# FFN outputs of four tiles finished by ScalarE and GpSimd, boundary tile numbers kept in registers, and new instruction orders

**Profile.** The page is one execution under the profiler, slowest core; times in us unless marked ns, Lnnn a source line. Parts: engine busy times, 40 slices in busy tenths (PEclk is TensorE's granted clock), DMA queues, the critical chain, the costliest instruction groups (busy, mean ns, idle before and its releaser), DMA issues.

```text
span 45.6 us, 1031 instructions
## 1 busy us (share of the span) xinstructions
PE 37.1 (81%) x277; PEld 32.0 (70%) x277; DVE 34.8 (76%) x177; ACT 24.5 (54%) x68; POOL 24.7 (54%) x41
## 2 busy tenths in 40 slices
PE   0998979999999739999999999999999983563000
PEld 0996969999977618999989999987899641121000
DVE  2419997769999999789999894947697999994000
ACT  0068531233530767989378893796589678820000
POOL 4999400378877887924700060004628679887730
PEclk9999999999999999999999999999999999999755
DMA  0359980003488465480199000000020202202220
GB/s 0 69 114 372 404 307 9 0 0 115 115 239 318 140 147 205 153 286 22 66 352 354 32 7 0 14 0 0 0 111 4 119 4 115 115 0 115 115 86 29
DMA packets 2837, 5.31 MB, mean 116 GB/s; under 512 B 592, under 2 KB 848, under 8 KB 2832
## 3 DMA queue, kind: packets, MB, share of 16 engines
q1 hardware_dynamic: 1584, 2.50, 15.6%
q0 software_dynamic: 672, 1.84, 12.1%
q10 hardware_dynamic: 576, 0.92, 5.7%
HBM read 2.36 MB, written 1.05 MB: 75 GB/s over the span
## 4 chain that ended last, share of the span: by engine, by line
PE 51%; DVE 18%; POOL 8%; issue 6%; DMA 6%; ACT 4%; DVEq 2%
PE ps_h L1049 22%; PE ps_y L1059 19%; POOL out L300 6%; DMA xs<-in_x 6%; PE ps_xt L1012 4%; DVE xs L545 3%; PE ps_y L976 3%; DVE res L607 2%; DVE z_max L564 2%; DVE gu L524 2%; DVE st L505 2%; DVE x L556 1%; DVEq L545 1%; POOL r L296 1%; ACT z_square L388 1%
## 5 line engine op out<-in xcount | busy, mean ns | idle before, releaser
L283 POOL DMA_INDIRECT xs<-in_x,token_of x7 | 7.0, 999 | 5.3 <-DVE token_of L720 3.7
L366 ACT ACTIVATE silu<-ps_h 128x256 f32<-128x256 f32 x14 | 5.3, 380 | 6.9 <-PE ps_h L1049 6.9
L300 POOL DMA_INDIRECT out<-res,token_of x7 | 7.0, 996 | 3.2 <-DVE res L607 1.9
L296 POOL TENSOR_TENSOR r<-square_sum,minus_half 128x1 f32<-128x1 f32 (+1 forms) x6 | 3.6, 607 | 9.3 <-ACT z_square L388 9.3
L1049 PE MATMUL ps_h<-xn_t,ctx_t 128*128 128x128 f32 (+1 forms) x56 | 7.4, 279 | 0.2 <-ACT xn_t L360 0.2
L1059 PE MATMUL ps_y<-tile_w,gu 128*128 128x256 f32 x28 | 7.4, 388 | 0.0
L1049 PE MATMUL ps_h<-xn_t,tile_w 128*128 128x128 f32 x56 | 7.1, 276 | 0.3 <-ACT xn_t L354 0.3
L1049 PEld LDWEIGHTS ps_h<-xn_t,ctx_t 128*128 128x128 f32 x56 | 7.0, 192 | 0.5 <-issue 0.4
L1049 PEld LDWEIGHTS ps_h<-xn_t,tile_w 128*128 128x128 f32 x56 | 6.7, 192 | 0.6 <-issue 0.5
L524 DVE TENSOR_TENSOR gu<-ps_h,silu 128x256 f32<-128x256 f32 x14 | 5.8, 417 | 1.6 <-ACT silu L366 1.4
L1059 PE MATMUL ps_y<-ctx_t,gu 128*128 128x256 f32 x28 | 6.9, 384 | 0.0
(11 more groups left out here) (137 smaller groups left out, 60.8 us busy)
## 6 DMA issues: line engine op xcount, KB each, us to landing
tile_w<-ctx_t SPq DMA_DIRECT2D x7, 256.0 KB, 2.4
ctx_t<-in_ctx ACTq DMA_DIRECT2D x2, 256.0 KB, 4.7
ctx_t<-in_ctx SPq DMA_DIRECT2D x2, 256.0 KB, 4.5
w_nat<-in_L_ffn_weight ACTq DMA_DIRECT2D x1, 256.0 KB, 5.2
xs<-in_x ACTq DMA_DIRECT2D x1, 128.0 KB, 2.6
out<-res SPq DMA_DIRECT2D x1, 128.0 KB, 2.0
xs<-in_x,token_of POOLq DMA_INDIRECT x7, 3.2
out<-res,token_of POOLq DMA_INDIRECT x7, 2.4
```

Source lines behind the costliest of these rows:

```text
L283: G.indirect_dma_start(out=xs[:, t, :], out_offset=None, in_=x_rows, in_offset=bass.IndirectOffsetOnAxis(ap=token_of[:, t - 1:t], axis=0), ...
L296: G.tensor_tensor(r2[:, a:b], square_sum[:, a:b], minus_half[:, 0:b - a], ALU.pow).then_inc(r2_ready, 1)
L300: G.indirect_dma_start(out=out_rows, out_offset=bass.IndirectOffsetOnAxis(ap=token_of[:, t - 1:t], axis=0), in_=res[:, t, :], in_offset=No ...
L366: A.activation(silu[:, i, :], ps_h[i % 2][:, 0:F], ACT.Silu).then_inc(silu_ready, 1)
```

**Starting point.**

| what | before |
|---|---|
| median of 3 runs (lowest to highest) | 47.75 us (47.72 to 47.97) |
| profiled execution, its own time | 47.38 us |
| its span | 45.6 us |
| granted TensorE clock, mean share of full speed | 0.969 |
| TensorE matmul busy | 37.1 us (81%) |
| VectorE busy | 34.8 us (76%) |
| ScalarE busy | 24.5 us (54%) |
| GpSimd busy | 24.7 us (54%) |
| chain that ended last, by engine | TensorE 51%, VectorE 18%, GpSimd 8% |
| finishing a tile on VectorE (L607) | 478 ns, 6 of one form |
| scatter of a tile on GpSimd (L300) | 996 ns, 7 times |

**Task.**

```python
def _L0_xattn_ref(hidden_states, token_ids, Wg, Wu, Wd):       # all three are ctx_2048
    expert_ids = jnp.minimum(tid // tokens_per_expert, E - 1)
    out = jnp.zeros_like(hidden_states)
    for e in range(E):
        g = jax.nn.silu(jnp.einsum('bsd,fd->bsf', hidden_states, Wg[e]))
        u = jnp.einsum('bsd,fd->bsf', hidden_states, Wu[e])
        y = jnp.einsum('bsf,df->bsd', g * u, Wd[e])
        out = jnp.where((expert_ids == e)[..., None], y, out)
    return out
def _L0_ffn_ref(x, weight):
    alpha = jnp.maximum(jnp.mean(jnp.abs(weight)), EPS)
    w_q = ste_quantize(weight, alpha, -1.0, 1.0)
    beta = jnp.maximum(jnp.max(jnp.abs(x), axis=-1, keepdims=True) / 127.0, EPS)
    x_q = ste_quantize(x, beta, -127.0, 127.0)
    return jnp.einsum('bsi,oi->bso', x_q, w_q) * alpha * beta
...
    x = x + _L0_xattn_ref(_layernorm(x, axis=-1), itok_BxS_13_99985, ctx_2048, ctx_2048, ctx_2048)
    x = x + _L0_ffn_ref(_layernorm(x, axis=-1), L0_ffn_weight)
```

**Change tried.** The boundary tile numbers are packed in another form, decoded once and put into VectorE's registers when they are loaded, so each boundary add uses a finished number. For tiles 0 to 3 ScalarE scales the FFN output from PSUM into a buffer, and GpSimd adds the tile's rows to it; tiles 4 to 7 stay with one VectorE pass. Two repeated waits are left out. The lists of all four compute engines have new orders.

```diff
+    FIRST_TURN = T - 4
+    SUMMED_BY_POOL = (0, 1, 2, 3)
...
+        scaled = sb("scaled", [P, T // 2, D])
...
         def tile_of_boundary(engine, all_digits, b):
-            return engine.snap(T - 1 - ((all_digits >> (2 * (BOUNDARIES - 1 - b))) & 3))
+            return engine.snap((all_digits >> (2 * (BOUNDARIES - 1 - b))) & 3)
...
+            def finish(t):
+                pool.wait_ge(scaled_ready, t + 1)
+                G.tensor_tensor(res[:, t, :], scaled[:, t, :], x1[:, t, :], ALU.add).then_inc(sum_ready, 1)
...
+            def scale_output(t):
+                act.wait_ge(o_ready, t + 1)
+                act.wait_ge(ab_ready, t + 1)
+                A.activation(scaled[:, t, :], o_bank(t)[:, 0:D], ACT.Identity, scale=alpha_beta[:, t:t + 1]
+                             ).then_inc(scaled_ready, 1)
...
                 elif kind == "boundary":
                     dve.wait_ge(y_added, i)
-                    after("b_masks")
-                    rows = xs[:, bass.ds(b_tiles[n - 1], 1), :].rearrange("p o d -> p (o d)")
+                    if n == 1:
+                        after("b_masks")
+                    rows = xs[:, FIRST_TURN:T, :][:, bass.ds(b_tiles[n - 1], 1), :].rearrange("p o d -> p (o d)")
...
                 b_tiles.extend(tile_of_boundary(dve, all_digits, b) for b in range(BOUNDARIES))
+                for tile in b_tiles:
+                    dve.compute_val(tile)
```

More of the change, by code:

```diff
@@ L228, in xattn_ffn_kernel @@
         rows_summed = sem("rows_summed")
+        scaled_ready, sum_ready = sem("scaled_ready"), sem("sum_ready")
         centered_ready, xn_half, xn_half_turned, xn_t_half = (
@@ L249, in _ @@
                              .rearrange("p o c -> p (o c)")).then_inc(tile_w_in[t], 16)
-            sp.wait_ge(res_ready, 1)
+            sp.wait_ge(sum_ready, 1)
             sp.dma_start(out_unsorted, res[:, 0, :]).then_inc(unsorted_out, 16)
@@ L296, in rstd2 @@
                 G.tensor_tensor(r2[:, a:b], square_sum[:, a:b], minus_half[:, 0:b - a], ALU.pow).then_inc(r2_ready, 1)
+            def finish(t):
+                pool.wait_ge(scaled_ready, t + 1)
+                G.tensor_tensor(res[:, t, :], scaled[:, t, :], x1[:, t, :], ALU.add).then_inc(sum_ready, 1)
             def scatter(t):
-                pool.wait_ge(res_ready, t + 1)
+                if t in SUMMED_BY_POOL:
+                    pool.wait_ge(sum_ready, t + 1)
+                else:
+                    pool.wait_ge(res_ready, t + 1 - len(SUMMED_BY_POOL))
                 G.indirect_dma_start(
@@ L310, in _ @@
             gather(3)
+            gather(4)
             rstd1(1)
-            gather(4)
             gather(5)
@@ L319, in _ @@
             rstd1(6, 7)
+            finish(0)
             rstd2(2, 3)
+            finish(1)
+            scatter(1)
+            finish(2)
+            scatter(2)
             rstd2(4)
-            scatter(1)
-            scatter(2)
-            rstd2(5)
+            finish(3)
             scatter(3)
             scatter(4)
+            rstd2(5)
             rstd2(6)
@@ L419, in _ @@
             silu_of(2)
+            sum_w()
             silu_of(3)
-            sum_w()
             evacuate_xn(1)
@@ L424, in _ @@
             silu_of(4)
-            quantize(0)
+            spread(0)
             evacuate_xn(2)
-            spread(0)
             evacuate_xn(3)
             scale_w()
-            evacuate_q(0)
+            quantize(0)
             silu_of(5)
@@ L433, in _ @@
             spread(1)
+            evacuate_xn(4)
             silu_of(6)
-            evacuate_xn(4)
+            evacuate_q(0)
+            center(2)
             evacuate_xn(5)
+            scale_output(0)
             silu_of(7)
-            center(2)
             spread(2)
             evacuate_xn(6)
+            quantize(1)
+            silu_of(8)
             evacuate_xn(7)
-            silu_of(8)
             center(3)
+            evacuate_q(1)
             spread(3)
-            quantize(1)
+            center(4)
+            scale_output(1)
             silu_of(9)
-            center(4)
+            quantize(2)
             silu_of(10)
-            evacuate_q(1)
-            quantize(2)
+            evacuate_q(2)
+            quantize(3)
+            scale_output(2)
+            quantize(4)
             silu_of(11)
             spread(4)
-            quantize(3)
-            evacuate_q(2)
-            quantize(4)
             evacuate_q(3)
+            silu_of(12)
+            evacuate_q(4)
+            scale_output(3)
             sum_added_rows()
-            silu_of(12)
+            silu_of(13)
             center(5)
             spread(5)
-            silu_of(13)
-            evacuate_q(4)
             center(6)
@@ L554, in add_y @@
                     dve.wait_ge(y_added, i)
-                    after("own")
                     V.scalar_tensor_tensor(x1[:, n, :], y, own[:, n - 1:n], xs[:, n, :], ALU.mult, ALU.add,
@@ L599, in output_scale @@
                 dve.wait_ge(step_ready, t + 1)
-                dve.wait_ge(out_alpha_ready, 1)
+                if t == 0:
+                    dve.wait_ge(out_alpha_ready, 1)
                 V.scalar_tensor_tensor(alpha_beta[:, t:t + 1], z_step[:, t:t + 1], r2[:, t:t + 1], out_alpha[:],
@@ L751, in place_boundaries @@
                 after("b_started")
-                mark("b_placed", V.tensor_scalar(b_before[:], b_start[:], -1.0 / P, float(R - 1), ALU.mult, ALU.add))
+                mark("b_placed", V.tensor_scalar(b_before[:], b_start[:], 1.0 / P, float(1 - FIRST_TURN), ALU.mult,
+                                                 ALU.add))
             def pack_boundaries():
@@ L835, in _ @@
             place_own()
+            size_rest()
+            size_whole()
             find_first_rest()
-            size_whole()
-            size_rest()
+            find_ends()
             find_rests()
-            find_ends()
+            find_base()
             part_rests()
             find_jump()
-            find_base()
             round_starts()
@@ L852, in _ @@
             choose_lane(1)
-            start_boundaries()
-            hit_tiles()
             collect_tokens()
             gate(0)
+            start_boundaries()
             place_boundaries()
+            offset_boundaries()
             vote_experts()
+            weigh_votes()
+            pack_experts()
+            gate(1)
             pack_boundaries()
[L860 to L864, removed]
             pack_digits()
+            hit_tiles()
+            gate(2)
             add_y(0)
[L867 to L870, removed]
             stats1(1)
+            add_y(1)
+            mean_w()
             moments1(1)
             gate(3)
-            add_y(1)
+            add_y(2)
+            scale_alpha()
+            stats1(2)
+            inverse_mean_w()
             normalize1(1)
-            add_y(2)
-            stats1(2)
+            stats1(3)
+            moments1(2)
+            compare_from()
+            moments1(3)
             add_y(3)
[L879 to L886, removed]
+            open_boundaries()
+            stats1(4)
+            end_boundaries()
             normalize1(2)
@@ L889, in _ @@
             gate(4)
+            largest(0)
+            moments1(4)
+            stats1(5)
+            mask_boundaries()
+            moments1(5)
+            step_of(0)
+            inverse_step(0)
+            clip_w()
             mask_hits()
[L891 to L894, removed]
             add_y(4)
-            clip_w()
-            scale_alpha()
             normalize1(4)
             gate(5)
+            stats1(6)
             normalize1(5)
-            stats1(6)
             stats1(7)
@@ L904, in _ @@
             moments1(7)
+            add_y(5)
             output_scale(0)
             gate(6)
-            add_y(5)
+            largest(1)
             normalize1(6)
             normalize1(7)
-            finish(0)
+            step_of(1)
+            inverse_step(1)
+            largest(2)
             gate(7)
             add_y(6)
[L913 to L916, removed]
+            add_y(7)
+            gate(8)
+            output_scale(1)
             step_of(2)
-            gate(8)
-            add_y(7)
             largest(3)
+            inverse_step(2)
+            largest(4)
+            step_of(3)
+            output_scale(2)
             take_rows()
-            inverse_step(2)
-            output_scale(1)
-            step_of(3)
+            output_scale(3)
+            step_of(4)
             own_rows()
             gate(9)
+            add_y(8)
+            inverse_step(3)
+            gate(10)
+            inverse_step(4)
             load_boundaries()
[L928 to L932, removed]
             gate(11)
             add_y(9)
-            finish(1)
-            inverse_step(4)
             add_y(10)
-            output_scale(2)
             add_y(11)
-            finish(2)
-            output_scale(3)
+            gate(12)
```

(52 more changed lines are left out.)

**Predicted.** The prediction took TensorE to be the bound from 17.1 to 37.5 us. It summed +0.6 us early, -0.3 in the middle and +0.1 in the tail to about +0.4 us: 48.15 us, range 47.0 to 49.0.

**Effect.** The change makes the kernel slower: 50.22 us (median of 6 runs, 49.68 to 51.9) against 47.55 us for the kernel before on the same chips (47.36 to 47.97).

What follows compares the result with a forecast made beforehand.

Steps and rivals of the forecast that it cites:

- VectorE normalizes tile 2 0.4 to 0.8 us later: Early stretch, before 17.1 us: VectorE's new order normalizes tile 2 a net 0.4 to 0.8 us later; counted as +0.6 us.
- A wait for the sum of the weights: Early stretch: VectorE, with add_y(0) behind gate(2), waits there for this sum before normalizing tile 2; no separate size given.
- From 17.1 to 37.5 us TensorE is the bound: Middle stretch: no matmul is taken away, so sparing VectorE returns at most about 0.3 us of TensorE idle time; counted -0.3 us.
- The additions to ScalarE and GpSimd fit into slack: Middle stretch, 17.1 to 37.5 us: the work added to these two engines fits into slack there; no cost was counted.
- The tail brings 0.1 us of gain to 0.3 us of loss: After the last matmuls: tile 6's maximum still precedes tile 7's add and finish(5) comes later; counted as +0.1 us.

**Why the prediction was wrong.**

The direction was right, the size was not: forecast +0.4 us, measured +2.7 us (the two profiled executions differ by 2.3 us). The main cause is the new instruction orders, VectorE's above all, in which steps that wait stand ahead of steps that TensorE needs. The largest piece that one edit gave back is the statistics of tile 4 ahead of the normalization of tile 2: with that one step moved back the kernel took 49.28 us instead of 50.22 us (1.031 instead of 1.053 of the kernel before). With that step moved back, the output scale rewritten with one tensor input and the hand-over of four tiles to ScalarE and GpSimd undone, the kernel still took 1.027 of the kernel before (1.014 to 1.039). The hand-over is a second cause, and the first one hides it: alone, in the old orders, it made the kernel take 1.026 (1.020 to 1.032).

In the profiled executions 1.01 of the 2.3 us arose before TensorE's transposes of tile 2, 1.11 us between these and the last item's matmuls, and 0.2 us behind them (tile 7's add followed its matmuls 0.09 us sooner, and the rest took 0.27 us longer).

**VectorE normalizes tile 2 0.4 to 0.8 us later, and a full TensorE carries it to the end: right in mechanism, one term mis-sized.** The term was 0.4 to 0.8 us and measured 1.01 us. The statistics of tile 4 were priced at their duration, 0.41 us. They cost their wait too: VectorE stood idle for 0.79 us until the gathered rows landed, 4.4 us after their issue. TensorE's transposes came 1.01 us later (18.07 instead of 17.06 us). The same step put early in the kernel before made them 0.84 us late, which shows that it suffices alone; moved back in the changed kernel, it made them 0.78 us earlier. A wait for the sum of the weights, which the forecast named here too, does not show: VectorE read that sum at 12.88 us without idle time.

**From 17.1 to 37.5 us TensorE is the bound, so the stretch can return at most 0.3 us, and it was counted as a gain of 0.3 us: this step failed.** That TensorE was full (20.35 of 20.40 us) bounds what the change could gain there, not what it could lose. From the transposes of tile 2 to the end of the last item's matmuls the kernel before took 20.38 us, the changed one 21.49 us: where a gain of 0.3 us was forecast, the stretch lost 1.11 us. TensorE waited 0.29 and 0.33 us for two gates of VectorE (the product that an item's second matmuls read), and each time VectorE had been held up by 0.4 us in a step that normally takes 0.21 us, the output scale. The other 0.5 us are booked as busy time, 20.86 instead of 20.38 us over the same 144 matmuls; no row says what lengthened them. Written with one tensor input that step was never held up, and the two waits were no longer reported; but the kernel took 50.01 us against 50.22 us (1.034 to 1.060 and 1.046 to 1.059 of the kernel before), so the delay is real in the trace and its cost in time is not shown.

With the statistics of tile 4 moved back and the output scale rewritten the same stretch, from the transposes of tile 2 to the last item's matmuls, took 21.07 us. With the two gates put back in their earlier place as well, and the finish of tile 5, it took 20.52 us, so these places in the orders made most of what was left of the loss there. The kernel's time still did not fall measurably (1.024, from 1.031): tile 6's add, from which tile 7's followed 1.63 us later in the kernel before, in the changed one and in this one, came at 37.31 instead of 36.26 us. The finish of tile 4, which had come to stand ahead of it, is 0.4 us of that, and a later start of that item's matmuls most of the rest. That the late orders of VectorE and TensorE around tiles 4 to 6 account for what is left is argued from these times; no run that put that whole part back was made, nor one that mended these places and undid the hand-over at once.

The Trainium skill says on its page "SBUF — State Buffer", in "Who interferes with whom", that a VectorE instruction with two inputs in SBUF and a GpSimd instruction that reads SBUF use the same read port, and that the later one waits until the earlier has ended. The trace agrees: the two long output scales ended with GpSimd's adds, and a maximum with one input that ran beside such an add took its usual 0.40 us. In one place the measurement goes another way: beside a GpSimd power of two columns (26.67 to 27.36 us in the kernel before), which reads SBUF too, such an output scale took its usual 0.20 us.

**The additions to ScalarE and GpSimd fit into slack: this step failed as well.** GpSimd was busy for only 54% of the span before, but not where it counts: its list ends with three scatters in a row, and these wait for the factor of tile 7. With the hand-over alone, in the old orders, the kernel took 48.80 us (1.026), and the chain that ended last ran from 32 us on through GpSimd: three adds of 0.73 us, each with about 0.3 us until the scatter behind it, made the factor of tile 7 and with it the last scatters 1.2 us late. In the changed kernel GpSimd became free for that factor later still, at 41.21 us, where the factor had started at 39.39 us before; but tile 7 itself came late too, and GpSimd then waited 0.24 us for ScalarE's part of the factor and 0.43 us for tile 5's result. Either delay alone would have moved the last scatters by more than a microsecond. So the losses overlap and do not add: with the statistics of tile 4 moved back and the output scale rewritten, the new orders took 1.031 of the kernel before with the hand-over and 1.027 without it.

**The tail brings 0.1 us of gain to 0.3 us of loss: right.** From tile 7's add to the end of the span the changed kernel took 7.98 us, the kernel before 7.71 us; the later finish of tile 5 (0.43 instead of 0.18 us of waiting ahead of the first of the last three scatters) is nearly all of the 0.27 us.

**The range**, 47.0 to 49.0 us, was too narrow because the middle, which lost 1.11 us, could only enter with a gain.

**What to carry to other kernels.**

A full engine bounds the gain from work taken off its neighbours, never the loss from reordering them; for each step that moves ahead, look for the wait it brings along (here rows that landed 4.4 us after their issue), not only its duration. The busy share of an engine says little when its list is a queue at the end: ask when it becomes free for the last step, before giving it work earlier in the list. An add on GpSimd can hold up a tiny VectorE instruction beside it, and the trace books that as duration, not as waiting.

**What the runs showed of the hardware.**

- A VectorE product of one element per partition with two tensors from SBUF took 0.61 and 0.66 us instead of 0.21 us when it met GpSimd's add of 128x256 (0.73 us); as one tensor with two per-partition scalars it took 0.27 us, add or not. A step with one tensor of 128x7 was held up as well: 0.32 instead of 0.15 us, ending with such an add. In the kernel before, two of these products ran beside GpSimd's powers of one or two columns and were not held up (0.20 to 0.22 us for all eight).
- After TensorE had stood idle for 1.58 us the granted clock fell to half for about 3.5 us; that is the lower of its two levels, 1.2 GHz. After 2.30 us it fell to a mean of 0.64 over 4.8 us. After 1.11 us, in the changed kernel's profiled execution, it stayed at full speed. In the tail of that execution it fell without a long wait: TensorE was busy for 0.81 of the 2.00 us from 40 to 42 us, with no wait above 0.65 us, and from 42.5 us on the clock was at half.
- Gathers of the same shape were there 4.4 us after their issue in one trace and 5.7 us in another (another tile); the median of the changed kernel's seven is 3.1 us.
